# A mixture-of-experts stage: the first layer transposed, with W1's blocks staged by VectorE as the stationary operand

### What is the reference?

```python
def _L0_ffn_ref(x, scores, expert_weights, expert_indices, w1, w2, bias):
    SL, BS, HS, FF, E, TOPK = (512, 2, 256, 1024, 8, 2)
    ...
    xs = xf[tok]                      # rows sorted by expert
    h = jax.nn.gelu(jax.lax.ragged_dot(xs, w1, tokens_per_expert), approximate=False)
    ys = jax.lax.ragged_dot(h, w2, tokens_per_expert)
    ys = ys * flat_w[order][:, None]
    out = jnp.zeros_like(xf).at[tok].add(ys)
    return out.reshape(sl, bs, hs) + bias

x = x + jnp.tanh(g_xattn[0]) * _L0_xattn_ref(_layernorm(x), ctx_1024, ctx_1024, ...)
x = x + jnp.tanh(g_ffn[0]) * _L0_ffn_ref(_layernorm(x), ...)
x = x + jnp.tanh(g_xattn[1]) * _L1_xattn_ref(_layernorm(x), ctx_1024, ctx_1024, ...)
x = x + jnp.tanh(g_ffn[1]) * _L1_ffn_ref(_layernorm(x), ...)
```

### What does the change do?

The first layer's product is turned round: a block of W1, 128 x 128, is the stationary operand and xst the moving one, so that h comes out transposed in PSUM and Gelu writes it as ht. The transposes of h and VectorE's copies of them are gone. So that the stationary operand has a fixed address, VectorE reads the expert's number and copies the expert's W1 (2,048 elements in each partition) into one of two buffers in Pt. TensorE reads the expert's number once a tile, for the second layer. ht moves to OT and VS, h alternates between four banks of PSUM, and the normalisation for the next block is done some tiles earlier and written to another place.

```diff
+        w1_staged = sem("w1_staged")
...
-                h=Pt[:, 0:2048].rearrange("p (q n) -> p q n", q=2),
-                ht=Pt[:, 2048:4096].rearrange("p (q c n) -> p q c n", q=2, c=FC),
+                w1=Pt[:, :].rearrange("p (q c n) -> p q c n", q=2, c=KC),
+                ht=[OT[:, :, :].rearrange("p q t -> p (q t)").rearrange("p (c n) -> p c n", c=FC),
+                    VS[:, :, :, :, :].rearrange("p g t h d -> p (g t h d)")[:, 0:FF].rearrange("p (c n) -> p c n", c=FC)],
...
         def normed(layer, p):
 
-            return XN_REST[p] if layer and p < 2 else XN[:, TB * ORDER[layer][p]:TB * ORDER[layer][p] + TB, :]
+            return XN[:, TB * ORDER[layer][p]:TB * ORDER[layer][p] + TB, :]
...
                 for half in range(2):
                     act.wait_ge(h_done, 2 * (2 * m + q + ahead) + half + 1)
-                    act.activation(M["h"][:, nq, half * 512:half * 512 + 512], bank(half),
-                                   ACT.Gelu).then_inc(gelu_done, 1)
+                    act.activation(M["ht"][nq][:, 4 * half:4 * half + 4, :].rearrange("p c n -> p (c n)"),
+                                   bank(2 * nq + half), ACT.Gelu).then_inc(gelu_done, 1)
...
             def tail(layer):
                 for i in range(EARLY, NT):
                     update(layer, i, 2 + i % 4)
+                    if i == NT - 4:
+                        dve.wait_ge(w1_in, 16 * E)
+                        stage_w1(0, 0, 0)
+
+            def stage_w1(m, q, ahead):
+
+                t = 2 * m + q + ahead
+                p = (q + ahead) % 2
+                wait(dve, h_done, 2 * t - 2)
+                e = dve.value_load(expert_i[0:1, bass.ds(t, 1)], min_val=0, max_val=E - 1)
+                dve.tensor_copy(M["w1"][:, p, :, :].rearrange("p c n -> p (c n)"),
+                                W1[:, bass.ds(e * (KC * FF), KC * FF)]).then_inc(w1_staged, 1)
...
-            def turned(m, q):
-
-                for half in range(2):
-                    dve.wait_ge(ht_turned, 2 * (2 * m + q) + half + 1)
-                    dve.tensor_copy(M["ht"][:, q, 4 * half:4 * half + 4, :].rearrange("p c n -> p (c n)"),
-                                    bank(2 + half)).then_inc(ht_ready, 1)
...
+            stage_w1(0, 1, 0)
             slots_turned(0, 0, 0)
             slots_turned(0, 1, 0)
 
             def expert_tile(m, q, t):
-                turned(m, q)
                 if t is None or t + 2 < SLOT_TILES:
                     slots_turned(m, q, 2)
-                if t == SLOT_TILES - 3:
+                    stage_w1(m, q, 2)
+                if t == SLOT_TILES - 7:
                     dve.wait_ge(biased, NT)
                     link(dve, norm_stats(NORM_TILES["rest"], "rest"))
-                elif t == SLOT_TILES - 2:
+                elif t == SLOT_TILES - 6:
                     root_norm("rest")
+                elif t == SLOT_TILES - 5:
                     dve.wait_ge(ab_in, AB_IN[1])
...
-                elif t == SLOT_TILES - 1:
+                elif t == SLOT_TILES - 3:
+                    dve.wait_ge(h_done, 2 * SLOT_TILES - 2)
                     norm_writes("rest", 1, 0, NORM_TILES["rest"])
-            over_tiles(dve, expert_tile)
+            over_tiles(dve, expert_tile, 7)
...
-            def expert_of(m, q, ahead):
-                t = 2 * m + q + ahead
-                return pe.value_load(expert_i[0:1, bass.ds(t, 1)], min_val=0, max_val=E - 1)
-
-            def hidden(m, q, ahead, e):
+            def hidden(m, q, ahead):
 
                 t = 2 * m + q + ahead
                 p = (q + ahead) % 2
                 pe.wait_ge(xst_ready, t + 1)
+                pe.wait_ge(w1_staged, t + 1)
                 for half in range(2):
-                    wait(pe, gelu_done, 2 * t + half - 1)
-                    for c in range(KC):
-                        last = pe.matmul(bank(half), M["xst"][:, p, c * P:(c + 1) * P],
-                                         W1[:, bass.ds(e * (KC * FF) + (c * FF + half * 512), 512)],
-                                         start=(c == 0), stop=(c == KC - 1))
+                    wait(pe, gelu_done, 2 * t + half - 3)
+                    for f in range(FC // 2):
+                        for c in range(KC):
+                            last = pe.matmul(bank(2 * p + half)[:, f * P:(f + 1) * P],
+                                             M["w1"][:, p, c, (half * (FC // 2) + f) * P:(half * (FC // 2) + f + 1) * P],
+                                             M["xst"][:, p, c * P:(c + 1) * P], start=(c == 0), stop=(c == KC - 1))
                     last.then_inc(h_done, 1)
 
             def expert_tile(m, q, t):
                 n = 2 * m + q
-                for half in range(2):
-                    pe.wait_ge(gelu_done, 2 * n + half + 1)
-                    wait(pe, ht_ready, 2 * n + half - 1)
-                    for c in range(4 * half, 4 * half + 4):
-                        last = pe.transpose(bank(2 + half)[:, (c % 4) * P:(c % 4 + 1) * P],
-                                            M["h"][:, q, c * P:(c + 1) * P], identf[:, :])
-                    last.then_inc(ht_turned, 1)
+                e = pe.value_load(expert_i[0:1, bass.ds(n, 1)], min_val=0, max_val=E - 1)
                 if t is None or t + 1 < SLOT_TILES:
-                    hidden(m, q, 1, expert_of(m, q, 1))
+                    hidden(m, q, 1)
                 if t is None or t + 2 < SLOT_TILES:
                     turn_slots(m, q, 2)
-                e = expert_of(m, q, 0)
-                pe.wait_ge(ht_ready, 2 * n + 2)
+                pe.wait_ge(gelu_done, 2 * n + 2)
                 wait(pe, ys_ready, n - 1)
                 for c in range(FC):
-                    last = pe.matmul(bank(4 + q)[:, 0:D], M["ht"][:, q, c, :],
+                    last = pe.matmul(bank(4 + q)[:, 0:D], M["ht"][q][:, c, :],
                                      W2[:, bass.ds(e * (FC * D) + c * D, D)], start=(c == 0), stop=(c == FC - 1))
                 last.then_inc(y_done, 1)
```

More of the change, by code:

```diff
@@ L163, in build_program @@
         XN = Pt[:, :].rearrange("p (i n) -> p i n", i=NT)
-        XN_REST = [OT[:, :, :].rearrange("p q t -> p (q t)").rearrange("p (i n) -> p i n", i=TB),
-                   VS[:, :, :, :, :].rearrange("p g t h d -> p (g t h d)")[:, 0:TB * D].rearrange("p (i n) -> p i n", i=TB)]
         XN_MOE = k32[:, 0:ROUTED * D].rearrange("p (i n) -> p i n", i=ROUTED)
@@ L250, in build_program @@
         xst_ready = sem("xst_ready")
+        w1_staged = sem("w1_staged")
         h_done = sem("h_done")
         gelu_done = sem("gelu_done")
-        ht_turned = sem("ht_turned")
-        ht_ready = sem("ht_ready")
         y_done = sem("y_done")
@@ L404, in over_batches, with over_tiles @@
             body(B * layer + B - 1, False, True)
-        def over_tiles(eng, body):
-            with eng.Fori(0, (SLOT_TILES - 3) // 2) as m:
+        def over_tiles(eng, body, last=3):
+            with eng.Fori(0, (SLOT_TILES - last) // 2) as m:
                 for q in range(2):
                     body(m, q, None)
-            for t in range(SLOT_TILES - 3, SLOT_TILES):
+            for t in range(SLOT_TILES - last, SLOT_TILES):
                 body(t // 2, t % 2, t)
@@ L1769, in key_step @@
                 elif kc == 0 and layer:
-                    pe.wait_ge(ht_ready, 2 * SLOT_TILES)
+                    pe.wait_ge(gelu_done, 2 * SLOT_TILES - 2)
                 mm = pe.matmul(qk_bank("k", p, c), weight(layer, 1)[:, kc, c * P:(c + 1) * P],
@@ L2035, in _ @@
             pe.wait_ge(x_upd, NT)
-            pe.wait_ge(w1_in, 16 * E)
-            hidden(0, 0, 0, expert_of(0, 0, 0))
+            hidden(0, 0, 0)
             pe.wait_ge(w2_in, 16 * (E - 4))
```

### What did one profiled run look like?

One profiled execution on the slowest core, in us unless ns is written; L12 is line 12 of the kernel. 1 busy time (PEld: TensorE's weight loads), 2 busy tenths in 40 slices (PEclk: granted clock), 3 DMA queues, 4 the chain that ended last, 5 costly groups with the idle time before them and its releaser, 6 DMA issues. The chain is left out here.

```text
span 936.7 us, 13689 instructions
## 1 busy us (share of the span) xinstructions
PE 856.5 (91%) x4092; PEld 433.9 (46%) x4093; DVE 631.4 (67%) x1264; ACT 498.5 (53%) x663; POOL 160.6 (17%) x285
## 2 busy tenths in 40 slices
PE   8799999999998999999998899999999979993098
PEld 6442333333354666667665423333333644441087
DVE  5889888888771222222357988888886578688942
ACT  1536777777752122212123577777777683697650
POOL 1233111111155000000026343000005303000000
PEclk9899999999998999999999999999999999997599
DMA  9596756665464111111048983333320000000011
GB/s 279 154 240 142 205 122 171 170 165 142 137 207 148 34 34 34 34 34 34 28 140 260 218 229 82 81 81 77 78 48 2 1 1 1 0 1 0 0 40 50
DMA packets 71325, 91.38 MB, mean 98 GB/s; under 512 B 26086, under 2 KB 56934, under 8 KB 71270
## 3 DMA queue, kind: packets, MB, share of 16 engines
q1 hardware_dynamic: 63564, 67.96, 28.8%
q0 software_dynamic: 5584, 19.93, 6.3%
q10 hardware_dynamic: 2128, 2.89, 1.0%
HBM read 62.90 MB, written 27.44 MB: 96 GB/s over the span
## 5 line engine op out<-in xcount | busy, mean ns | idle before, releaser
L1365 DVE TENSOR_REDUCE MX<-PS 128x1 f32<-128x512 f32 x512 | 320.5, 682 | 39.4 <-PE PS L1829 38.7
L976 ACT ACTIVATE Pt<-PS 128x1024 f32<-128x1024 f32 x256 | 248.2, 1021 | 101.6 <-PE PS L1850 101.6
L1829 PE MATMUL PS<-KSt,BIG 96*128 96x512 bf16 x512 | 173.7, 382 | 9.1 <-DVE MX L1365 3.9
L1850 PE MATMUL PS<-BIG,KSt 99*128 99x512 bf16 x512 | 150.0, 379 | 0.2 <-DMA BIG<-MR 0.2
L1861 PE MATMUL PS<-Pt,VS 128*17 128x512 f32 x1024 | 136.2, 598 | 0.0
L1829 PEld LDWEIGHTS PS<-KSt,BIG 96*128 96x128 bf16 x512 | 40.1, 96 | 153.3 <-DVE MX L1365 97.8
L2006 PE MATMUL PS<-BIG,KSt 128*128 x184 | 85.1, 606 | 0.6 <-issue 0.6
L2028 PE MATMUL PS<-BIG,Pt 128*128 x368 | 84.2, 382 | 1.1 <-DVE Pt L1484 1.1
L1484 DVE COPY Pt<-PS 128x512 f32<-128x512 f32 x46 | 29.7, 686 | 81.7 <-PE PS L2017 81.7
L2094 PE MATMUL PS<-KSt,BIG 128*128 128x512 f32 x192 | 83.2, 593 | 1.6 <-DVE KSt L1580 0.9
L1850 PEld LDWEIGHTS PS<-BIG,KSt 99*128 99x128 bf16 x512 | 49.7, 98 | 52.5 <-ACT Pt L976 2.3
(11 more groups left out here) (203 smaller groups left out, 1034.0 us busy)
## 6 DMA issues: line engine op xcount, KB each, us to landing
qk_parts<-BIG SPq DMA_DIRECT2D x64, 192.0 KB, 3.2
BIG<-in_w POOLq DMA_DIRECT2D x12, 1024.0 KB, 5.8
BIG<-qk_parts SPq DMA_DIRECT2D x32, 192.0 KB, 3.3
KSt<-qk_parts SPq DMA_DIRECT2D x32, 192.0 KB, 3.8
v_rows<-BIG SPq DMA_DIRECT2D x8, 544.0 KB, 4.6
VS<-v_rows SPq DMA_DIRECT2D x32, 136.0 KB, 3.0
BIG<-qk_parts SPq DMA_DIRECT2D x32, 128.0 KB, 3.9
KSt<-qk_parts SPq DMA_DIRECT2D x32, 128.0 KB, 4.0
```

Of the source, the lines that this page charges most:

```text
L976: act.activation(PP[:, 2 * (kc % 2) + half, :, :].rearrange("p h t -> p (h t)"), ST[half], ACT.Exp, scale=DK ** -0.5).then_inc(exp_done, 1)
L1365: dve.tensor_reduce(MX[:, g % 2, i % TB, i // TB:i // TB + 1], ring(i), AX.X, ALU.max, negate=True).then_inc(max_taken, 1)
L1829: pe.matmul(ring(i), QS[0:ROWS, g, h, qc * P:(qc + 1) * P], KS[0:ROWS, g, h, :], start=True, stop=True).then_inc(max_done, 1)
L1850: last = pe.matmul(ST[half][:, i * S:(i + 1) * S], KS[0:ROWS + PARTS, g, h, kc * P:(kc + 1) * P], QS[0:ROWS + PARTS, g, h, :], start=True, ...
```

### How long did it take before?

| | |
|---|---|
| time, median of 3 | 938.81 us (938.12 to 944.18) |
| profiled execution | 938.41 us, span 936.7 us |
| PE busy | 856.5 us (91%) |
| PEld (weight loads) busy | 433.9 us (46%) |
| VectorE (DVE) busy | 631.4 us (67%) |
| ScalarE (ACT) busy | 498.5 us (53%) |
| GpSimd (POOL) busy | 160.6 us (17%) |
| expert tiles, 360 to 400 us | PE 40.0 us busy, DVE 8.6, ACT 7.9, granted clock 1.00 |

### What happened to the run time?

Run time went down by 1.6%.

The changed kernel takes 925.17 us (median of 4, 923.78 to 927.37) where the kernel before took 939.07 us in the same comparison: ratio 0.9843, 95% interval 0.9802 to 0.9884. By that ratio it is faster by 1.6%; the two medians are 13.9 us apart. The profiled execution's span went from 936.7 to 922.2 us, 14.5 us less.

A forecast was written before the change was run, and what follows sets the result against it. The prediction took TensorE to set the pace through the expert tiles: 938.8 us, less 21.3 for h's transposes and a wait, plus 1 for shorter first-layer passes, gave 918.5; it predicted 918 us, range 911 to 938.

The forecast's parts named there:

- the transposes hold 0.88 us a tile and go, 20.2 us, and 1.1 us of a wait at the end: Expert tiles, TensorE: removing h's transposes saves 20.2 us, and the last tile's wait for VectorE's copy 1.11; together 21.3 us.
- a pass of 128 columns comes every 107 to 119 ns, 0.05 us a tile: First layer on TensorE: 32 passes with overlapping weight loads take 3.4 to 3.8 us a tile; 1 us added in all.
- the rival of 975 us: First layer: weight loads pace it at 190 ns each, 2.5 us more on 23 tiles; slower by over 1% given 0.10.
- VectorE's copy fits: Expert tiles: VectorE's new 2,048-element copy takes about 1.2 us and hides under the second layer's 3.62 us, even at twice that.
- the normalisation is moved ahead and has time: End of the expert stage: the normalisation, moved ahead, still has time; no cost was put in the sum.

### Why was the prediction right, and where it was off?

The prediction was 918 us in a range of 911 to 938, faster with a chance of 0.79. Measured were 925.17 us against 939.07, ratio 0.9843 (0.9802 to 0.9884). Direction and range held. The gain was 13.9 us between the medians, 14.5 in the profiled spans, where the sum had 20.3. In the spans, about 2.0 of the difference is the price of the short passes above the 1 us allowed, 0.5 the slot rows, 1.9 a wait behind the tiles, and 1.6 the start: 0.7 us were lost ahead of the tiles, where the first tile's transposes should have given 0.9.

**The main cause.** TensorE sets the pace in the 23 expert tiles, and the change takes eight transposes of h a tile off it, 0.87 us each tile, while the one fetch of the expert's number (the read of that number from SBUF into a register) that is left to TensorE stands where it costs nothing. Both are needed. From the first pass of the tiles' second layer to the next block's projections the kernel before took 178.5 us and the changed one 161.4. With eight idle transposes a tile put into the changed kernel the stretch took 178.8 us and the kernel 942.52 us, against 942.4 for the kernel before. With the fetch alone put back between the slots' transposes and the second layer it took 176.3 us, and the kernel 944.1 in one run. With the transposes alone taken out of the kernel before, it took 174.8 us: 3.7 us gained of the 20 that they hold. With the transposes taken out and both fetches put at the top of the tile, W1 still the moving operand, it took 160.8 us and the kernel 927.0 (ratio 0.9858, 0.9827 to 0.9889), within the noise as much gained as by the change. (The variants of the kernel before without transposes feed h untransposed to the second layer; only their time counts.) So W1 as the stationary operand is not what saves time; it makes the transposes unnecessary.

**The step "the transposes hold 0.88 us a tile and go, 20.2 us, and 1.1 us of a wait at the end".** The size was right. In the kernel before, the transposes and that wait hold 20.5 us of the stretch, 22 tiles' worth. With the transposes out and the slot rows loaded early the stretch took 156.0 us, 22.5 less than before: those 20.5, and 2.0 that late slot rows cost the kernel before. But the reason given was incomplete. I took TensorE's row of instructions without gaps as proof that removing some of them gives their time. It would not have. In these runs a fetch is hidden only if the waits before it in the program are over early enough. The slot rows' transfer is issued behind the store of the tile before's result and lands about 2 us later; in the kernel before it landed in time or nearly so (in alternate tiles the second layer starts 0.28 to 0.40 us behind the slots' transposes, not 0.22), because the transposes of h stood in front of the first layer. Without them the wait for the rows lasts until the first layer ends, and a fetch behind it shows as mostly 0.5 to 0.6 us of idle time, some 0.7 us a tile more from the slots' transposes to the second layer. The change also moved the fetch to the top of the tile, under the second layer before. The prediction left that half of the change out of its sum. That its number held is luck in this point: the argument would have forecast the same gain for the transposes alone, which brought 3.7 us.

**The step "a pass of 128 columns comes every 107 to 119 ns, 0.05 us a tile".** The bounds held, the term was too small. In the kernel before with its first layer in pieces of 128 columns and nothing else changed, a pass came every 112 ns, the first layer took 3.57 us where it had taken 3.44, and the stretch 2.9 us more; the whole kernel was slower by a ratio of 1.0038 (1.0019 to 1.0058). So 3 us, not 1; this is the term of the sum that was sized too small. That a load of 190 ns hides behind a pass of 112 was right, and the rival of 975 us, one load every 190 ns, is excluded by the same number.

**What the sum did not have: slot rows just in time.** The stretch of the changed kernel, 161.4 us, is 5.4 over the 156.0 of the variant with neither transposes nor late rows. Short passes account for 2.9. The rest, 2.5 us, lies in tiles in alternation whose rows arrive as the first layer ends: a first layer of mostly 3.62 to 3.73 us against 3.57, 0.31 us to the second layer against 0.22, and a second layer of 3.55 against 3.46. With idle transposes put into the changed kernel, which give the rows more time, 1.8 of the 2.5 us came back. But the kernel before paid 2.0 us for its late rows too, so they account for only 0.5 us of what the forecast missed: 20.5 less 2.9 less 0.5 is the 17.1 us measured.

**The step "VectorE's copy fits".** Right: 1.23 us for 2,048 elements, 0.5 us for the fetch ahead of it, and no wait of TensorE for it in the tiles.

**The step "the normalisation is moved ahead and has time".** Right, but what follows the tiles has lost 1.9 us (459.7 us to the end of the span instead of 457.8) for another reason. Without the transposes the last tile's result is stored 3.1 us behind the start of the large context loads instead of 5.4, GpSimd's first gather of the results starts 5.8 us behind the store instead of 3.7, and TensorE waits 4.9 us at the projections instead of 2.9. With the loads issued a tile earlier the gather came 2.0 us behind the store and the wait was 2.3 us. The kernel took 923.01 us then (ratio 0.9805, 0.9759 to 0.985), which isn't clear of the changed kernel's own ratio.

**Ahead of the tiles.** The changed kernel's first attention starts 2.0 us later (78.6 against 76.6 us), where the change alters no step of the program. Its TensorE waited 2.4 us for a transfer at 53.4 us where before it waited 1.3, and the granted clock was 0.50 between 54 and 57 us, the lower of its two levels, against 1.00 before. In the four traces with the changed kernel's tiles that start lies at 77.8 to 79.1 us, in four of the five with the earlier kernel's tiles at 76.1 to 76.8, and in the fifth at 78.4. Whether it belongs to the change stays open. From the first tile's first layer to its second layer the changed kernel takes 9.6 us instead of 11.1 (291.50 to 301.09 against 289.23 to 300.36), with no transposes in between, which gives 1.5 us back.

### What carries over to other kernels?

A gapless engine shows that it sets the pace, not that its work can be removed at face value: ask which waits and which fetches into registers stand behind one another in its program, and how much slack the transfers have that the removed work was giving them. Put a register fetch ahead of the waits, under long work, and issue a transfer as soon as its buffer is free, not behind a store that waits for the newest result. And where the profile names a releaser that the instruction doesn't depend on, look for what comes before it in program order.

### What did the runs show of the hardware?

- A fetch of a number from SBUF into a register is short by itself, but in the open it costs an engine about half a microsecond: VectorE stands idle 0.5 us before nearly every copy of W1, TensorE mostly 0.5 to 0.6 us ahead of the second layer when the fetch is behind the slot rows' wait, and nothing visible when it is issued under other work.
- Passes of 128 columns in f32 start every 112 ns for 32 in a row, each with a weight load whose row lasts 190 ns: a load's row is longer than the spacing of the passes, so the rows of loads overlap.
- VectorE's copy from SBUF to SBUF and GpSimd seem to get in each other's way; no run separates the two. The one indirect DMA that GpSimd issued while VectorE copied W1 took 1.85 us where the others take 0.96, and the copy that began as GpSimd was adding biases took 1.71 us where the others take 1.23. The three other traces with the changed kernel's tiles have the same two rows, 1.85 and 1.71 or 1.72 us:

```profile
283.36 1.85 POOL L819 DMA_INDIRECT slot_rows<-KSt,pos_i  x1 [0.30 <-issue]
...
283.87 1.23 DVE L1473 COPY Pt<-BIG 128x2048 f32 x1 [0.54 <-issue]
...
286.50 11.96 POOL L827 TENSOR_TENSOR X<-X,bias_row 128x256 f32<-128x256 f32 x16
286.61 1.71 DVE L1473 COPY Pt<-BIG 128x2048 f32 x1 [0.26 <-issue]
```

The Trainium skill, "SBUF — State Buffer", section "SBUF: two separate sides", says that VectorE in a two-port mode and GpSimd lock a shared port against each other for a whole instruction, an f32 copy within SBUF among them. By that rule, the trace agrees: the indirect DMA's row, though it starts 0.51 us ahead of the copy's, ends at 285.21, just behind the copy at 285.10, and the later copy is longer by 0.48 us, part of a GpSimd addition, which takes 0.79 us on average.
- With a store of 128 KB issued 3.1 us behind the first of four large loads, GpSimd's gather of the stored rows starts 5.8 to 6.5 us behind the store; with the store 10.2 us behind the loads it is 2.0 us.
